# Cross attention keys of all four batches made at the start, stored in DRAM and loaded per pair of heads

## What was changed

The keys of all four batches are made at the start, pair of heads by pair of heads, in 32 steps (`keys`): a step makes two heads of one batch, squares them, scales them into one of three staging tiles, and stores them to a new DRAM buffer `kTs`. The squares are summed by matmuls into 64 rows of one bank, and all 64 norm rows are turned into their inverse roots and split into three bfloat16 parts once (`norms_k`), stored in `rks`. For a batch, `loadK` loads each pair of heads into `kT` after the scores of that pair of the batch before, and `loadR` loads its norms into `rk3`. `s4` of every batch now projects queries alone; each query evacuation waits for the scores of the same head of the batch before, where formerly the first one waited for the last scores. The keys use two banks (`SC`, `PT`) at that time; the group means of the last ternary quantization go through one bank (`OP`) in place of two. All places in `PLAN` are new; only the line of the keys for TensorE is shown of it.

```diff
         def norms(region):
 
-            sqr, e0 = cut(region, 0, 2, 2 * S)
-            parts = [region[0:96, e0 + i * S:e0 + i * S + S // 2].bitcast(BF16) for i in (3, 4)]
-            return sqr, region[0:96, e0:e0 + 2 * S], region[0:96, e0 + 2 * S:e0 + 3 * S], *parts
+            sqr, e0 = cut(region, 0, 2, S)
+            return sqr, region[0:NH, e0:e0 + S]
...
         YB = {0: W1, 1: PT}
-        GMB, M4B, KB = [SC, OP], [SC, OP], [SC, OP]
+        GMB, M4B, KB = OP, [SC, OP], [SC, PT]
+
+
+        NK = B * NH // 2
+        sqK = [hB, hTB]
+        kst = [thB[:, :, :], t1B[:, :, :], t2B[:, 0:2, :]]
+        cxK = [cxTs[0][:, :], cxTs[1][:, :], cxTs[2][:, :], t2B[:, 2, :]]
+        hot64 = f32(achB[:, 0, :])[:, 0:127]
+        rkall, rkrest = hTB[0:64, 0, :], hTB[0:64, 1, :]
+        rkp = [hB[0:64, 0, i * P:(i + 1) * P] for i in range(2)] + [hB[0:64, 1, 0:P]]
...
-                "kp": {0: ((0, 1100.60), (1.5, 1100.61), (2, 1182.86), (3, 1240.57), (4, 1243.48), (5, 1261.89), (6, 1261.90), (6.5, 1263.46), (8.5, 1264.57),)},
...
+                "kp": {0: ((0, 151.11), (4, 161.01), (4.5, 191.24), (5, 194.35), (5.5, 194.76), (6, 194.77), (7.5, 208.23), (8.5, 213.16), (9, 213.37), (9.5, 216.38), (10, 216.39), (10.5, 221.09), (11, 225.10), (11.5, 306.75), (12, 306.76), (13, 306.77), (14, 313.06), (15.5, 319.84), (16, 319.85), (17, 324.17), (17.5, 332.87), (19.5, 337.61), (20, 546.34), (23, 554.43), (23.5, 554.44), (24, 554.45), (24.5, 556.86), (25, 557.57), (26, 565.71), (26.5, 628.50), (27, 628.81), (27.5, 656.13), (31.5, 663.59), (32.5, 792.00),)},
...
-                load(cxTs[b % 3][:, :], "cxT", b, f"cxT{b % 3}")
+                if b % 3 == 0:
+                    load(cxTs[b % 3][:, :], "cxT", b, f"cxT{b % 3}")
...
             def fillK():
 
-                for j in range(NH // 2):
-                    yield at_kp(max(j - 1, 0) - 4)
-                    if j >= NQ:
-                        sp.wait_ge(*at(None, "k0.pe", "k", j - NQ))
+                yield at_kp(-4)
+                for b in range(1, B):
+                    load(cxK[b], "cxT", b, f"cxT{b}")
+                for j in range(NQ):
                     sp.dma_start(slotQ(j), a["wqk"][j]).then_inc(dma_sem(f"ringQ{j % NQ}"), 16)
+                for n in range(NK):
+                    yield at_kp(n + 0.8)
+                    j, b = divmod(n, B)
+                    sp.wait_ge(*at(None, "k0.act", "kT", n))
+                    sp.dma_start(a["kTs"][b * (NH // 2) + j], flat(kst[n % 3])).then_inc(dma_sem(f"ks{n % 3}"), 16)
+                    if b == B - 1 and j + NQ < NH // 2:
+                        sp.wait_ge(*at(None, "k0.pe", "k", n))
+                        sp.dma_start(slotQ(j + NQ), a["wqk"][j + NQ]).then_inc(dma_sem(f"ringQ{j % NQ}"), 16)
+                yield at_kp(NK + 4)
+                sp.wait_ge(*at(None, "k0.dve", "rlo"))
+                for i in range(3):
+                    sp.dma_start(a["rks"][i], rkp[i]).then_inc(dma_sem("rks"), 16)
+
+            def loadK():
+
+                for b in range(B):
+                    for j in range(NH // 2):
+                        yield place("kl", 0, b * (NH // 2) + j)
+                        if b:
+                            sp.wait_ge(*at(b - 1, "sa.pe", "sc", 2 * j + 1))
+                        elif j == 0:
+                            sp.wait_ge(*at(None, "prep.pe", "m4", NH // 2 - 1))
+                            spilled(sp, "q7s")
+                            for i in range(3):
+                                sp.wait_ge(dma_sem(f"ks{i}"), 16 * len(range(i, NK, 3)))
+                        sp.dma_start(kT[:, 2 * j:2 * j + 2, :].rearrange("p a b -> p (a b)"),
+                                     a["kTs"][b * (NH // 2) + j]).then_inc(dma_sem(f"kT{j}"), 16)
+
+            def loadR():
+
+                for b in range(B):
+                    yield place("kr", 0, b)
+                    if b:
+                        sp.wait_ge(*at(b - 1, "sa.pe", "bk", NH - 1))
+                    else:
+                        sp.wait_ge(dma_sem("rks"), 48)
+                        sp.wait_ge(*at(None, "prep.pool", "iota"))
+                    for i in range(3):
+                        sp.dma_start(rk3[32 * i:32 * i + NH, :].bitcast(F32), a["rks"][i, NH * b:NH * b + NH, :]).then_inc(dma_sem("rk3"), 16)
...
-                        yield at_kp(kj + 1)
-                        sp.wait_ge(*at(None, "k0.pe", "k", kj))
+                        yield at_kp(B * kj + B + 0.9)
+                        sp.wait_ge(*at(None, "k0.pe", "k", B * kj + B - 1))
...
-            def keys0():
-
-                for j in range(NH // 2):
-                    yield at_kp(j + 0.4)
-                    act.wait_ge(*at(None, "k0.pe", "k", j))
-                    if j == 0:
-                        spilled(act, "q7s")
-                    if j >= 2:
-                        act.wait_ge(*at(None, "k0.pe", "nk", j - 2))
-                    s.activation(N4[0][0][:, j % 2, :], KB[j % 2][:, :], ACT.Square).then_inc(*sig("k0.act", "sq", j))
-                    s.activation(kT[:, 2 * j:2 * j + 2, :], halves(KB[j % 2]), ACT.Copy, scale=gqk[:, 2:3]).then_inc(*sig("k0.act", "kT", j))
+            def keys():
+
+                for n in range(NK):
+                    yield at_kp(n + 0.4)
+                    act.wait_ge(*at(None, "k0.pe", "k", n))
+                    if n >= 2:
+                        act.wait_ge(*at(None, "k0.pe", "nk", n - 2))
+                    s.activation(sqK[n % 2][:, :, :], halves(KB[n % 2]), ACT.Square).then_inc(*sig("k0.act", "sq", n))
+                    if n == 0:
+                        act.wait_ge(*at(None, "prep.dve", "gqk"))
+                    if n >= 3:
+                        act.wait_ge(dma_sem(f"ks{n % 3}"), 16 * (n // 3))
+                    s.activation(kst[n % 3], halves(KB[n % 2]), ACT.Copy, scale=gqk[:, 2:3]).then_inc(*sig("k0.act", "kT", n))
+                yield at_kp(NK + 1.4)
+                act.wait_ge(*at(None, "k0.pe", "nk", NK - 1))
+                act.wait_ge(*at(None, "prep.pool", "iota"))
+                s.activation(rkall, AR[0:64, 0:S], ACT.Ln, scale=1.0 / P, bias=eps5[0:64, :]).then_inc(*sig("k0.act", "ln"))
+                act.wait_ge(*at(None, "k0.act", "ln"))
+                s.activation(rkall, rkall, ACT.Exp, scale=-0.5).then_inc(*sig("k0.act", "rn"))
...
-                        if b:
-                            act.wait_ge(*at(b - 1, "sa.pe", "sc", NH - 1))
-                        else:
+                        if b == 0:
                             act.wait_ge(dma_sem("m4s"), NM4 * 16)
                             act.wait_ge(*at(None, "prep.pool", "iota"))
+                    if b:
+                        act.wait_ge(*at(b - 1, "sa.pe", "sc", n))
                     act.wait_ge(*at(b, "s4.pe", "kq", n))
                     if n >= 2:
                         act.wait_ge(*at(b, "s4.pe", "nq", n - 2))
-                    elif b == 0:
-                        act.wait_ge(*at(None, "k0.pe", "nk", NH // 2 - 1))
-                    w = 2 * S if b else S
-                    s.activation(sqr[:, n % 2, 0:w], ring[n % 2][:, 0:w], ACT.Square).then_inc(*sig("s4.act", "sq", n))
-                    i = s.activation(qT[:, n, :], ring[n % 2][:, 0:S], ACT.Copy)
-                    if b:
-                        i = s.activation(kT[:, n, :], ring[n % 2][:, S:], ACT.Copy, scale=gqk[:, 2:3])
-                    i.then_inc(*sig("s4.act", "ev", n))
+                    s.activation(sqr[:, n % 2, 0:S], ring[n % 2][:, 0:S], ACT.Square).then_inc(*sig("s4.act", "sq", n))
+                    s.activation(qT[:, n, :], ring[n % 2][:, 0:S], ACT.Copy).then_inc(*sig("s4.act", "ev", n))
                 yield at_head4(b, NH + 0.6)
                 act.wait_ge(*at(b, "s4.pe", "nq", NH - 1))
-                s.activation(nrm, nb[0:96, :], ACT.Ln, scale=1.0 / P, bias=eps5[0:96, :]).then_inc(*sig("s4.act", "ln"))
+                s.activation(nrm, nb[0:NH, 0:S], ACT.Ln, scale=1.0 / P, bias=eps5[0:NH, :]).then_inc(*sig("s4.act", "ln"))
                 act.wait_ge(*at(b, "s4.act", "ln"))
                 s.activation(nrm, nrm, ACT.Exp, scale=-0.5).then_inc(*sig("s4.act", "rn"))
...
-                    mm(AR[:, n:n + 1], ones[:, :], wsum[:, n:n + 1]).then_inc(*sig(K, "tot", n))
+                    mm(OP[:, n:n + 1], ones[:, :], wsum[:, n:n + 1]).then_inc(*sig(K, "tot", n))
...
+                        if 4 * n + j:
+                            pe.wait_ge(*at(None, "prep.dve", "sc", *divmod(4 * n + j - 1, 4)))
+                        mm(GMB[:, :], blockmean, tmpb[0][:, 512 * j:512 * j + 512]).then_inc(*sig(K, "gm", n, j))
...
                             pe.wait_ge(*at(None, "prep.dve", "sc", 2, 3))
+                            pe.wait_ge(*at(None, "k0.act", "kT", NK - 1))
...
 
-            def keys0():
-
-                for j in range(NH // 2 + 1):
-                    if j < NH // 2:
-                        yield at_kp(j)
```

(148 more changed lines are left out.)

36 lines of the change are left out of this document (6 added, 30 removed), and 391 rows, old and new, of the table PLAN.

## What the kernel has to compute

```python
def _L2_xattn_ref(hidden_states, encoder_hidden_states, Wq, Wk, Wv, Wo, gq, gk):
    ...
    def rmsnorm(x, g, eps=EPS):
        var = jnp.mean(jnp.square(x), axis=-1, keepdims=True)
        return x * jax.lax.rsqrt(var + eps) * g
    B, Sq, _ = hidden_states.shape
    Skv = encoder_hidden_states.shape[1]
    D = gq.shape[0]
    H = Wq.shape[1] // D
    scale = 1.0 / np.sqrt(D)
    q = (hidden_states @ Wq).reshape(B, Sq, H, D)
    k = (encoder_hidden_states @ Wk).reshape(B, Skv, H, D)
    v = (encoder_hidden_states @ Wv).reshape(B, Skv, H, D)
    q = rmsnorm(q, gq)
    k = rmsnorm(k, gk)
    scores = jnp.einsum('bqhd,bkhd->bhqk', q, k) * scale
    attn = jax.nn.softmax(scores, axis=-1)
    out = jnp.einsum('bhqk,bkhd->bqhd', attn, v)
    out = out.reshape(B, Sq, H * D)
    return out @ Wo
...
x = x + jnp.tanh(g_xattn[2]) * _L2_xattn_ref(_layernorm(x, axis=-1), ctx_1024, L2_xattn_Wq, ...)
```

## Where the time went without the edit

| | before |
|---|---|
| time, median of 3 runs | 1079.76 us (1079.28 to 1082.18) |
| the profiled execution's own time | 1082.69 us |
| its span in the profile | 1080.9 us |
| TensorE matmuls (PE) busy | 856.8 us, 79% |
| VectorE (DVE) busy | 737.9 us, 68% |
| ScalarE (ACT) busy | 531.3 us, 49% |
| GpSimd (POOL) busy | 274.2 us, 25% |
| bytes moved by DMA | 99.39 MB, mean 92 GB/s |
| chain that ended last | PE 37%, DVE 31%, waits for nothing shown ("issue") 15%, POOL 9%, ACT 6% |

### Profiler output for the unedited kernel

How to read it: one execution, slowest core, us unless ns; L and a number is a source line. 1 busy time by engine, 2 the same in 40 slices (tenths; PEclk the granted TensorE clock), 3 DMA queues, 4 the chain that set the end, 5 groups by cost and what they waited for, 6 DMA issues and landing times.

```text
span 1080.9 us, 13019 instructions
## 1 busy us (share of the span) xinstructions
PE 856.8 (79%) x4024; PEld 630.9 (58%) x4024; DVE 737.9 (68%) x1800; ACT 531.3 (49%) x1250; POOL 274.2 (25%) x362
## 2 busy tenths in 40 slices
PE   3365599865899887997987899989998689798465
PEld 1121366544678666665776676669866558476244
DVE  4799967784456997887669888854587743354632
ACT  7654643422563554665533555753454445464313
POOL 1200131102133114431642143406100514100205
PEclk9666689987999999897999999989999989699557
DMA  7622455523433202330542133206211324110002
GB/s 260 196 97 80 134 158 175 167 85 84 133 114 118 59 20 60 103 126 15 141 137 64 50 93 109 63 13 191 85 44 50 88 59 119 43 39 21 15 0 69
DMA packets 46627, 99.39 MB, mean 92 GB/s; under 512 B 4952, under 2 KB 16608, under 8 KB 45408
## 3 DMA queue, kind: packets, MB, share of 16 engines
q1 hardware_dynamic: 37344, 73.40, 21.8%
q0 software_dynamic: 9216, 25.17, 8.4%
HBM read 89.12 MB, written 9.44 MB: 91 GB/s over the span
## 4 chain that ended last, share of the span: by engine, by line
PE 37%; DVE 31%; issue 15%; POOL 9%; ACT 6%; SPq 1%; DMA 0%; POOLq 0%; DVEq 0%; ACTq 0%
PE bk L1260 24%; PE bk L1334 5%; DVE ssm_u L1866 4%; PE bk L1572 2%; DVE ssm_u L1860 2%; PE bk L1541 2%; POOL arA L846 2%; DVE lnbuf L1771 1%; DVE mx L2084 1%; ACT arB L1145 1%; POOL lnbuf L800 1%; DVE arB L2097 1%; POOL aclA L866 1%; PE bk L1684 1%; PE bk L1327 1%
## 5 line engine op out<-in xcount | busy, mean ns | idle before, releaser
L1260 PE MATMUL bk<-hTA,ringT 128*128 128x256 f32 x448 | 115.4, 405 | 1.5 <-DMA ringT<-in_w 0.8
L800 POOL TENSOR_TENSOR lnbuf<-lnbuf,mhalf 128x2 f32<-128x2 f32 x32 | 26.2, 818 | 356.0 <-DVE lnbuf L1777 356.0
L1260 PEld LDWEIGHTS bk<-hTA,ringT 128*128 128x128 f32 x448 | 89.9, 205 | 18.4 <-issue 2.1
L1145 ACT ACTIVATE arB<-bk,nb,rqs 128x256 f32<-128x256 f32 x128 | 70.9, 560 | 30.9 <-DVE nb L2087 30.7
L1866 DVE TENSOR_TENSOR_SCAN ssm_u<-ssm_da,ssm_u 128x512 f32<-128x512 f32 x64 | 81.0, 1265 | 4.7 <-DVE ssm_u L1860 0.5
L1260 PE MATMUL bk<-qk 128*128 128x256 f32 x288 | 79.6, 403 | 5.3 <-ACT arB L1145 2.9
L1260 PE MATMUL bk<-arB,cx 128*128 128x256 f32 x256 | 70.8, 400 | 9.4 <-DVE qk L2132 8.3
L1896 DVE SCALAR_TENSOR_TENSOR t1A<-thA,bk 128x256 f32<-128x256 f32 x88 | 36.6, 416 | 53.9 <-ACT thA L1070 53.5
L1185 ACT ACTIVATE arB<-bk 128x512 f32<-128x512 f32 x64 | 38.2, 596 | 61.9 <-PE bk L1541 61.7
L1334 PE MATMUL bk<-ringM,arB 128*128 128x256 f32 x256 | 66.6, 382 | 1.4 <-ACT arB L1194 1.4
L1063 ACT ACTIVATE ssm_da<-sdl,nega 128x255 f32<-128x255 f32 x128 | 57.0, 501 | 20.5 <-DVE ssm_u L1866 20.0
(11 more groups left out here) (333 smaller groups left out, 2212.9 us busy)
## 6 DMA issues: line engine op xcount, KB each, us to landing
ringT<-in_w SPq DMA_DIRECT2D x56, 384.0 KB, 3.1
ringQ<-in_wqk SPq DMA_DIRECT2D x40, 384.0 KB, 3.1
ring<-q3s POOLq DMA_DIRECT2D x32, 384.0 KB, 3.5
ring<-q7s POOLq DMA_DIRECT2D x32, 384.0 KB, 3.6
ringM<-m4s SPq DMA_DIRECT2D x32, 256.0 KB, 2.6
q3s<-qk SPq DMA_DIRECT2D x4, 512.0 KB, 7.6
q7s<-qk SPq DMA_DIRECT2D x4, 512.0 KB, 4.0
qk<-in_wo SPq DMA_DIRECT2D x4, 512.0 KB, 4.3
```

The lines of the kernel that those rows point to most:

```text
L800: g.tensor_tensor(lnr, lnv, mhalf[:, 0:2], ALU.pow).then_inc(*sig(f"{k}.pool", "lnr"))
L1145: s.activation(pm[:, t, :], bank[:, t * S:t * S + S], ACT.Exp, bias=nb4[:, n, t:t + 1], scale=scale(t), accum_out=den4[:, n, t:t + 1]).the ...
L1260: return t_.matmul(dst, lhsT, rhs, start=start, stop=stop)
```

## On the chip

New time over old: 0.9849, so faster.

The changed kernel takes 1064.65 us (median of 4 runs, 1062.76 to 1065.75), beside 1080.55 us for the kernel before, measured together with it: a ratio of 0.9849, 95% interval 0.9833 to 0.9865. It is 1.5% faster, 16 us.

A forecast was written before the change was run, and what follows sets the result against it. The prediction took the kernel from batch 1 on to be near TensorE's throughput, with VectorE and issue waits sharing the path. It summed 1079.8 - 29 + 12 to about 1063 us, with 1042 to 1088 holding it 8 times in 10.

The forecast's parts named there:

- The term of 29 us: Three later projection stages: 48 us of TensorE work leave, 16 us each; some 60% counts, a gain of 29 us.
- the reading that stood behind the 29 us: Stretch of 650 to 700 us, a changed projection: TensorE near its throughput, busy 46.58 of 50 us, VectorE 42.96.
- The term of 12 us: First 150 us or so: added key work mostly fits beside VectorE, but some scan steps stand behind it, costing 12 us.
- The feared way to the slower side: Start: 57 us added at low clock overfill 38 us of gaps, delaying the first scan 35 us; about 1090 us; slower 0.21.

## Review

### Why the prediction was right

The forecast was 1063 us, the time is 1064.65 us. The direction and the mechanism were right: TensorE's work taken out of the later stages gained more than its return at the start cost. Two terms of the sum were too large and a third was missing, and they nearly cancelled each other; that the number came within 2 us is partly luck.

- The main cause, as measured: key matmuls and half of the norm columns left the query projection stages of batches 1 to 3, which in the new order TensorE limits. With the key work alone removed from the kernel before, in its old order (TensorE's, ScalarE's and VectorE's part of it), the time was 1066.36 us beside 1082.12 us. With TensorE's and ScalarE's part put back into the changed kernel the time was 1087.13 us, with TensorE's two matmuls alone 1088.91 us, and with ScalarE's part alone 1063.71 us, as if nothing had been added. So it is TensorE's time, as the prediction said, and neither ScalarE's nor the new order. VectorE's split of the key norms, which stayed out of all these runs, does not make the gain by itself: without it, but with the rest of the old work back, the changed kernel is no faster than the kernel before. It stands for 2.0 us on the chain ahead of the last attention, and was not put back alone.
- The term of 29 us, 48 us of TensorE's work leaving of which 60% counts because VectorE and issue share the path, was too much. The price came from busy times, about 1.0 us per head (48.3 us over 48). Where heads follow one another without anything between, the timeline shows 2.15 us per head before and 1.60 us after, 0.55 us less: 26 us for 48 heads. Of that, 22 to 25 us arrived in the new order (1087.13 less 1064.65, and 1088.91 less 1063.71) and about 16 us in the old one. Part of the difference is that matmul records overlap: a key's two records read 0.59 us, while the next matmul starts 0.43 us after the key; by starts the removed work held 0.86 us per head. The larger part is that 0.31 us per head came back as small gaps between the steps. The Trainium skill says, in "Trainium Kernel Development and Optimization", section "Performance Expectations", that matmul busy time is a bad metric for the distance to roofline, since matmuls are pipelined; this case's trace agrees, 1.0 us of busy time per head for the removed work against 0.86 us by starts.
- Also the reading that stood behind the 29 us was only half right. The prediction took the stretch of 650 to 700 us, where TensorE is busy 46.58 of 50 us, for near its throughput. The chain that ended last runs through 661 to 704 us of the kernel before on VectorE, 32.2 us against 0.4 us of TensorE; there the removal alone shortened nothing (42.3 us after 42.2 us). It took the new order as well for TensorE to set the length of this stage.
- The term of 12 us, for steps of the scan that would stand behind the added work at the start, was wrong: the early key work cost nothing that the runs can tell. With 24 of its 32 steps left out the kernel took 1064.18 us, against 1064.65 us with all of them. The prediction took TensorE's gaps as they were, 38 us in 50 to 150 us, at a clock of 0.73 and 0.63. With the keys in them TensorE worked 89.6 of these 100 us instead of 62.2, and the granted clock was 0.97 and 1.00; the scan's own matmuls got shorter, 623 ns in place of 900. With a quarter of the keys, at a clock of 0.76, the queries of batch 0 were evacuated from 284.0 us on, with all of them from 283.9 us on, so the steps behind were held back in neither. The Trainium skill's "TensorE: Matmul & The Clock Gate", section "What's actually happening", has the clock throttled by default and released by activity; the three runs with 79, 94 and 116 us of TensorE in the first 150 us, at mean clocks of 0.73, 0.81 and 0.99, agree.
- The feared way to the slower side, added work at the low clock that overfills the gaps and holds the first scan back, did not come about: the work fitted, and the clock did not stay low. Which of the two was needed was not separated.
- A term was missing: the rest of the change, with its new order, new waits and loads of the keys. With the removed work put back, the changed kernel is slower than the kernel before, by 0.5% (ratio 1.0052, 1.0033 to 1.0071) and with TensorE's part alone by 1.0% (1.0066 to 1.0127), some 5 to 10 us, although the early keys are free. In the changed kernel the projections of batch 1 begin 18.1 us later than before (462.2 against 444.1 us), about half of which is there when the queries of batch 0 end (316.6 against 307.1 us), and the shortening of the first stage, 14.9 us, does not quite make up for it. Which of the moved places, waits or loads does it was not isolated. The same new order lets the shorter stages come through: in the old one, with the removal alone, TensorE fell from 41.34 to 33.87 us of work in the second stage and the stage still lasted 43 us, with 37.8 us of VectorE's work mixed into it; in the new one it lasts 27 us.

So the sum that held is about -22 to -25 us for TensorE's removed work in the new order, +5 to +10 us for the rest of the change and 0 for the early keys, in place of -29 and +12. The terms depend on each other: in the old order the removed work, with ScalarE's and VectorE's part of it, was worth 16 us.

### What to carry to other kernels

Work that depends on inputs alone is worth moving from a stretch that TensorE limits to a stretch where it idles, and idle TensorE time at a low granted clock holds more than it seems to, since filling it can raise the clock for the work that is already there. Price removed matmuls by the distance between starts in a stretch where they follow one another, not by their busy time, and allow for gaps that come back. Before counting on a shorter stage, look at which engine the chain that ended last runs through there: if it is another engine, whose work lies between the steps, the order has to change as well, or the stage stays as long as it was.

### What the runs showed that was not expected

- The keys and their norms have 65.0 us of matmuls in the first 150 us, and leaving three quarters of the key steps out moved the end by nothing that can be measured (1064.18 against 1064.65 us). TensorE's busy time there rose by 36.6 us alone, from 79.46 to 116.03 us: the other matmuls, 191 records before and 193 after, fell from 79.5 to 51.0 us as the mean granted clock rose from 0.73 to 0.99.
- Taking 7.5 us of TensorE's work out of a stage of 43 us did not shorten it at all as long as 37.8 us of VectorE's work were mixed in, although TensorE had been busy for 41.34 us of it. A busy share of 96% was not enough to tell that TensorE set the stage's length: the chain that ended last ran through it on VectorE.
